# Stage two's eight sequences as straight-line code on every engine instead of a loop over the middle six

### Which function is being tuned?

```python
x = L0_attn_hidden_states                       # (8, 512, 512)
xn = _layernorm(x, axis=-1)
# attention: 16 heads of 32, rotary positions, causal softmax, output projection
# experts: router, best 4 of 64 per token, 64 slots for each expert, silu-gated, plus a shared expert
x = x + _L0_attn_ref(xn, Wq, Wk, Wv, Wo) + _L0_ffn_ref(xn, w_router, w_gate, w_up, w_down, w_sh_gate, ...)
```

### Which lines change?

Each engine's stream of stage two holds all eight sequences one after another; the sequence number is a constant throughout, and the loop with its branch and registers is gone. The loop of stage one stays.

```diff
         def all_steps(step, eng):
 
-            for g in range(NG):
-                step(0, g)
-            with nc.Fori(1, B - 1, engines=bass.OrderedEngineSet([eng.engine]), hint_back_edge=True) as i:
+            for i in range(B):
                 for g in range(NG):
                     step(i, g)
-            for g in range(NG):
-                step(B - 1, g)
```

### What did one profiled run look like?

The page is one execution under the profiler, slowest core; times in us unless marked ns, Lnnn a source line. Parts: engine busy times, 40 slices in busy tenths (PEclk is TensorE's granted clock), DMA queues, the critical chain, the costliest instruction groups (busy, mean ns, idle before and its releaser), DMA issues.

```text
span 1440.3 us, 26412 instructions
## 1 busy us (share of the span) xinstructions
PE 1341.4 (93%) x8296; PEld 829.2 (58%) x8296; DVE 799.2 (55%) x2818; ACT 652.2 (45%) x1769; POOL 456.3 (32%) x763
## 2 busy tenths in 40 slices
PE   5989898857999999999999999999999999999986
PEld 4877777744545565555556555655555555555544
DVE  5777777744456446645754554456447545644540
ACT  2212121212465555545654565465456545644651
POOL 1345554461223133223322322333232223222322
PEclk9999999978999999999999999999999999999977
DMA  6232323153566457547545655576467447545512
GB/s 203 88 117 88 117 88 119 58 208 67 189 210 202 152 139 227 182 143 180 172 148 158 196 172 163 134 221 213 128 153 232 149 146 200 157 140 160 163 52 37
DMA packets 142497, 218.64 MB, mean 152 GB/s; under 512 B 21120, under 2 KB 88448, under 8 KB 142416
## 3 DMA queue, kind: packets, MB, share of 16 engines
q1 hardware_dynamic: 125872, 192.29, 39.4%
q0 software_dynamic: 16576, 25.74, 10.9%
HBM read 184.30 MB, written 33.98 MB: 152 GB/s over the span
## 4 chain that ended last, share of the span: by engine, by line
PE 67%; DVE 5%; issue 4%; ACT 2%; DMA 1%; SPq 0%; POOL 0%; DVEq 0%; ACTq 0%
PE ring L56 16%; PE ring L1332 9%; PE ea L1250 7%; PE ring L1303 6%; PE ring L1267 6%; PE eb L1250 6%; PE ring L1317 6%; PE o_bank L1362 5%; PE ring L1338 1%; PE ring L1372 1%; DVE shift_t L1154 1%; ACT wide L1014 1%; PE ring L1278 1%; DVE by_sin L1113 1%; DVE qk L1116 1%
## 5 line engine op out<-in xcount | busy, mean ns | idle before, releaser
L1014 ACT ACTIVATE wide<-wide,bias 128x128 f32<-128x128 f32 (+2 forms) x384 | 217.2, 571 | 192.1 <-DVE bias L1138 192.1
L861 POOL TENSOR_TENSOR pool_idle<-pool_zero 128x1 f32<-128x1 f32 x288 | 57.3, 199 | 763.3 <-ACT prob L996 302.0
L996 ACT ACTIVATE prob<-ring 128x512 f32<-128x512 f32 (+1 forms) x384 | 171.0, 532 | 110.3 <-PE ring L1338 110.2
L1132 DVE CUSTOM_DVE_ANT_0 wide<-ring,mask 128x128 f32<-128x128 f32 (+2 forms) x384 | 172.9, 508 | 22.7 <-issue 20.8
L1332 PE MATMUL ring<-qk 32*128 32x512 f32 (+3 forms) x1024 | 146.3, 481 | 19.0 <-DVE shift_t L1154 18.2
L76 POOL DMA_INDIRECT slots<-entry,row_u x128 | 135.1, 1055 | 37.3 <-issue 37.0
L1250 PE MATMUL ea<-wgu,xeT 128*64 128x384 f32 x512 | 117.1, 539 | 0.7 <-ACT xeT L949 0.7
L1332 PEld LDWEIGHTS ring<-qk 32*128 32x128 f32 x1024 | 66.0, 188 | 89.4 <-issue 44.7
L1317 PE MATMUL ring<-qk 32*128 32x512 f32 (+3 forms) x1024 | 110.7, 474 | 6.7 <-DVE peak L1132 3.2
L56 PE MATMUL ring<-xo_h,w_h 128*128 128x512 f32 x256 | 108.4, 424 | 4.9 <-DVE by_cos L1105 1.5
L1250 PE MATMUL eb<-wgu,xeT 128*64 128x384 f32 x512 | 110.6, 512 | 0.0
(11 more groups left out here) (171 smaller groups left out, 2685.6 us busy)
## 6 DMA issues: line engine op xcount, KB each, us to landing
wgu<-in_w_gate SPq DMA_DIRECT2D x128, 384.0 KB, 4.4
wgu<-in_w_up SPq DMA_DIRECT2D x128, 384.0 KB, 5.2
wdn<-in_w_down SPq DMA_DIRECT2D x64, 768.0 KB, 6.4
x_in<-in_x SPq DMA_DIRECT2D x8, 1024.0 KB, 5.9
xn_rows<-xn SPq DMA_DIRECT2D x8, 1024.0 KB, 4.3
out_rows<-y_out SPq DMA_DIRECT2D x32, 256.0 KB, 2.0
x_rows<-xn_rows SPq DMA_DIRECT2D x8, 1024.0 KB, 10.4
out_rows<-x_rows POOLq DMA_DIRECT2D x32, 256.0 KB, 4.1
```

What stands on the lines that cost most here:

```text
L996: nc.scalar.activation(prob[:, h, KOFF[first]:KOFF[first] + width], bank_of("t", g, u, h)[:, 0:width], ACT.Exp, scale=SCALE)\
L1014: last = nc.scalar.activation(part, part, ACT.Exp, bias=bias[:, PLACE[t], h:h + 1], scale=SCALE, accum_out=total[:, PLACE[t], h:h + 1])
L1132: last = nc.vector.tensor_tensor_reduce(out=kept(u, h)[:, col:col + width], in0=part, in1=mask[:, S - width:S], scale=1.0, scalar=-3e38, o ...
```

### How fast was the old version?

| what | value |
|---|---|
| median of 3 runs | 1444.27 us (1439.73 to 1448.48) |
| profiled execution, its own time | 1441.91 us |
| span of the profile | 1440.3 us |
| TensorE matmul busy | 1341.4 us (93%) |
| VectorE / ScalarE / GpSimd busy | 799.2 / 652.2 / 456.3 us |
| packets of the instruction queues | 26 (0.43 MB) and 23 (0.19 MB) |
| stage two, first matmul to the end | about 326 to 1440 us |

### What did the forecast say?

TensorE was taken to bound the kernel where the change acts; 1444.3 - 3.6 (register work) - 5.9 (stop at the loop's end) = 1434.8 us. Forecast 1435 us, 8 times in 10 between 1424 and 1450 us.

### Faster or slower?

Faster: a run takes 1.1% less time than it did.

The changed kernel took 1425.8 us against 1442.0 us for the kernel before, median of four runs each (ratio 0.9886, 95% interval 0.9845 to 0.9926). Timed a second time on one chip beside ten runs of the kernel before it took 1425.54 against 1437.12 us (0.9930, 0.9898 to 0.9961). So it is faster by roughly 12 us; the first four runs of the kernel before were longer than its later ones, the changed kernel's were not.

What follows compares the result with a forecast made beforehand.

Steps and rivals of the forecast that it cites:

- two terms, 3.6 and 5.9 us: Stage two: register work in 24 looped steps, about 3.6 us, and VectorE's stop at the loop's end, 5.9 us.
- the chain of waits crosses the branch back on it alone, without a gap: Between looped sequences, TensorE goes from last expert matmul to next scores without a gap; busy 131.64 of 134.30 us.
- The code of sequence 7 was not there when the loop ended: Start of sequence 7: VectorE stands still 5.19 us, read as code after the loop not there yet.
- That stop costs 5.9 us: Start of sequence 7: TensorE idles 2.38 us, then clock 0.73 for 12.80 us costs some 3.5 us.
- Register work on the other engines is hidden and brings little: Looped sequences: TensorE's chain hides the other engines' loop register work, so taking it away brings little there.
- the last step's 0.15 us holds for all 24 steps, 3.6 us: Last step of four: 26.30 us written out, 26.45 looped; if register work, 24 looped steps give about 3.6 us.
- Each middle sequence might miss its code the first time, about 1476 us: Six middle sequences: each misses once behind weight loads, adding 6 x 5.9 us; slower by over 0.5% had chance 0.15.

### Why was the prediction right in direction and too small?

The main cause: VectorE's loop. With VectorE alone written out and every other engine looped the kernel took 1426.05 us against 1436.63 us before (ratio 0.9918); with VectorE alone looped and every other engine written out, 1435.25 us (0.9995). The change gained 0.9930 in its second timing. Two things in VectorE's stream make up nearly all of it: a stop of VectorE where its loop ended (7.26 us of the first step of sequence 7, the one behind the loop), and register work in each of the six looped sequences (0.8 us each, some 4.8 us). The sum, some 12 us, fits the 11.6 us between the medians of the second timing.

The forecast, 1434.8 us, was 9.3 us above the 1425.5 us of that timing. Of these 7.2 us are its starting value: three runs gave 1444.3 us for the kernel before, ten later ones 1437.1. Its two terms, 3.6 and 5.9 us, were 2.1 us short together.

- *TensorE bounds stage two, and the chain of waits crosses the branch back on it alone, without a gap.* The first half is right: TensorE is busy 129.98 of 132.72 us in a looped sequence and 129.55 of 131.81 in a written-out one. The second isn't: at the start of a looped sequence some of TensorE's first scores begin 0.20 us later than in a written-out one, because VectorE's copy of the expert product does (3.05 against 2.84 us into the step). The profile counts this wait as busy time: TensorE's idle time in that step is 0.43 us in both.
- *The code of sequence 7 was not there when the loop ended, and straight code has no such stop.* Right, and shown. Cutting the loop in two made the kernel slower by 8.1 us (ratio 1.0058), with a VectorE stop of 5.81 us at the new place. In the kernel in which only VectorE loops, leaving out the 4.7 MB of weights that move meanwhile (one run) shortened the stop from 4.84 to 1.75 us and the step from 45.35 to 39.13 us. The packets agree: in the kernel before no instruction packet moves between 590 and 1270 us, then one of each queue between 1274 and 1275 us, among the weight loads, and VectorE goes on at 1276.44 us. The Trainium skill ("Runtime: NRT & Kernel Launch", Instruction fetch mechanics) says that an engine fetches its next block of instructions while it executes the current one, and must wait for a fetch where a branch leads out of what it holds. The trace agrees for straight code; here the wait came where the loop was left, while the branch back shows none on TensorE.
- *That stop costs 5.9 us.* Mis-sized: 7.26 us (45.76 to 38.50). Idle time was as read, 2.82 against 0.43 us in the step. But the matmuls' busy time grew by 4.87 us (38.07 to 42.94), where the sum had 3.5 us from the mean clock of one stretch. The clock is in there, and a wait too: the 16 score matmuls around the stop took 0.91 and 2.69 us instead of 1.15, the 32 behind them 4.50 us instead of 2.36. Comparing the step with a like step gives the whole price; one mean over part of it did not.
- *Register work on the other engines is hidden and brings little; the last step's 0.15 us holds for all 24 steps, 3.6 us.* This is the step that failed. VectorE's register work is not hidden, and it is the larger part: with TensorE looped and VectorE written out a middle sequence took 131.96 us, with TensorE written out and VectorE looped 132.46, with both looped 132.72. VectorE is busy just 55% of the span, but TensorE waits for its results in every step: TensorE stood idle 2.74 and 2.62 us of a middle sequence in the two kernels where VectorE looped, 2.26 and 2.28 us in the two where it was written out. And the last step, the only one that sequence 0 shares with the loop, stands for the others only roughly: the four differ by 0.24, 0.26, 0.23 (mostly 0.14) and 0.18 us, some 4.8 us for six sequences instead of 3.6. The trace shows the register instructions before VectorE's copy of the expert product (0.20 us); which others cost the rest was not tried.
- *Each middle sequence might miss its code the first time, about 1476 us.* It did not: no stop of VectorE in the changed kernel's stage two without a known releaser is longer than 2.51 us, and the same stop took 2.58 us in the loop. (The 1476 us keep the stop behind the loop beside six new ones; six alone would be 1470.)
- *The rest of the 16.0 us between the two spans* is the granted clock in code that the change leaves alone: 2.3 us up to the end of sequence 0 (clock 0.83 against 0.87 at the start of stage two) and 3.4 us in the last step and the tail (0.71 and 0.75 against 0.80 and 0.81). Sequences 1 to 6 lost some of their gain to it: they shrank by 3.0 instead of some 4.8 us, because six steps instead of five fell into a stretch of lower clock, which costs some 1.7 us each (31.40 against 29.70 us, clock 0.95). The second timing has these averaged out, and shows 11.6 us where the first showed 16.2. That the tail's clock has nothing to do with the change was not shown; that last step took 24.4 to 27.1 us in the kernels run here, and 24.99 us in both profiles of the changed one.

### What carries over to other kernels?

Look at the engine that leaves a loop, not only at the branch back: a stop with no releaser at the first instructions behind it, while the weights are loading, can be code on its way (look for a packet of an instruction queue there), and here it was had back by writing out the stream of that one engine. With the loop cut in two ScalarE (4.00 us) and TensorE (2.30 us) stopped with nothing to wait for too. An engine that is busy half the time still sets the pace where the bottleneck waits for its chain in every step, so the price of register work is to be read on each step of the loop body and not on one. Where a difference is of the size of the spread between runs, add up the steps that the change touches and set apart what the clock did elsewhere.

### What did the runs show of the hardware?

The loop's code was loaded once and not on each pass: between 590 and 1270 us, while the loop ran, 117.73 MB moved in the kernel before and no instruction packet; between 590 and 1260 us of the changed kernel there were 63. Instruction queues (packets, MB, share of 16 engines) of the kernel before, then after:

```profile
q8 instruction: 26, 0.43, 0.1%
q14 instruction: 23, 0.19, 0.0%
```

```profile
q8 instruction: 62, 1.02, 0.3%
q14 instruction: 50, 0.41, 0.1%
```

With VectorE alone written out q14 has 37 packets, so the five further copies of VectorE's sequence are about 14 packets (0.11 MB); streaming them beside the weight loads cost nothing that can be seen, while the code asked for at the end of the loop cost 7.26 us.

A short stop is dear in part because of the clock. TensorE idled 2.38 us behind VectorE's stop, and in the 6.77 us after it the granted clock was 0.54, so mostly 1.2 instead of 2.4 GHz:

```profile
1277.23:1284.00 6.77, 6.77 (x44) 3.07 (x44) 4.97 (x26) 2.93 (x8) 1.61 (x2) 0.54 0.24 44
```

Without the loads the stop was 1.75 us, TensorE did not idle, and the clock stayed at 1.00.
